# Keys on the queries' path, residual sums on GpSimd, and the router behind the first expert chunk

**Profile.** The page is one execution under the profiler, slowest core; times in us unless marked ns, Lnnn a source line. Parts: engine busy times, 40 slices in busy tenths (PEclk is TensorE's granted clock), DMA queues, the critical chain, the costliest instruction groups (busy, mean ns, idle before and its releaser), DMA issues.

```text
span 128.4 us, 2125 instructions
## 1 busy us (share of the span) xinstructions
PE 119.5 (93%) x698; PEld 100.0 (78%) x698; DVE 84.2 (66%) x312; ACT 55.7 (43%) x113; POOL 24.1 (19%) x32
## 2 busy tenths in 40 slices
PE   6996999999999968999999999999999968899990
PEld 6385979988898867988988989889989867757530
DVE  0868899485649984766676697738457989684010
ACT  3568415856135223253431151791411704874602
POOL 1434713504150068000000030000000114030000
PEclk9999959999999999999999999999999999999999
DMA  3999120031200000000000000000000000000022
GB/s 116 325 325 352 55 87 0 5 123 27 95 0 8 0 0 0 0 3 5 0 0 0 0 0 5 0 0 3 0 0 5 0 0 0 0 0 0 0 82 82
DMA packets 3467, 5.46 MB, mean 43 GB/s; under 512 B 385, under 2 KB 1665, under 8 KB 3458
## 3 DMA queue, kind: packets, MB, share of 16 engines
q1 hardware_dynamic: 3456, 5.34, 12.6%
q10 hardware_dynamic: 2, 0.00, 0.0%
HBM read 4.82 MB, written 0.52 MB: 42 GB/s over the span
## 4 chain that ended last, share of the span: by engine, by line
PE 84%; DVE 7%; issue 3%; ACT 2%; POOL 2%; ACTq 0%; DVEq 0%; POOLq 0%
PE expert_ps L1053 19%; PE gate_ps L1018 6%; PE gate_ps L1019 6%; PE val_ps L1021 6%; PE val_ps L1018 6%; PE val_ps L1019 6%; PE gate_ps L1021 6%; PE expert_ps L1136 3%; PE side L1136 3%; PE val_ps L912 2%; PE expert_ps L912 2%; DVE ln_stats L564 2%; PE gate_ps L929 1%; PE gate_ps L917 1%; DVE x L737 1%
## 5 line engine op out<-in xcount | busy, mean ns | idle before, releaser
L448 ACT ACTIVATE silu_g<-gate_ps 128x512 f32<-128x512 f32 x32 | 19.0, 597 | 44.2 <-PE gate_ps L1021 38.5
L1053 PEld LDWEIGHTS expert_ps<-w_sb,gated 128*128 128x128 f32 x256 | 31.0, 192 | 2.6 <-DVE x L737 1.2
L1053 PE MATMUL expert_ps<-w_sb,gated 128*128 128x128 f32 x256 | 31.3, 275 | 1.0 <-DVE x L737 1.0
L726 DVE TENSOR_TENSOR gated<-val_ps,silu_g 128x512 f32<-128x512 f32 x32 | 22.1, 690 | 11.2 <-PE val_ps L1021 8.8
L310 POOL TENSOR_TENSOR ln_rstd<-ln_var,neg_half_power 128x2 f32<-128x2 f32 (+1 forms) x12 | 10.3, 854 | 77.0 <-DVE ln_var L571 76.9
L737 DVE SCALAR_TENSOR_TENSOR x<-expert_ps,route,x 128x128 f32<-128x128 f32 x56 | 15.8, 344 | 9.1 <-PE expert_ps L1053 6.6
L1018 PE MATMUL gate_ps<-xn_hi,w_lo 128*128 128x512 f32 x32 | 14.0, 438 | 1.3 <-issue 1.3
L1019 PE MATMUL val_ps<-xn_hi,w_hi 128*128 128x512 f32 x32 | 12.7, 396 | 0.0
L1019 PE MATMUL gate_ps<-xn_hi,w_hi 128*128 128x512 f32 x32 | 12.7, 396 | 0.0
L1018 PE MATMUL val_ps<-xn_hi,w_lo 128*128 128x512 f32 x32 | 12.7, 395 | 0.0
L1021 PE MATMUL val_ps<-xn_lo,w_hi 128*128 128x512 f32 x32 | 12.6, 395 | 0.0
(11 more groups left out here) (204 smaller groups left out, 170.3 us busy)
## 6 DMA issues: line engine op xcount, KB each, us to landing
w_raw<-w SPq DMA_DIRECT2D x8, 256.0 KB, 4.5
w_sb<-w SPq DMA_DIRECT2D x8, 128.0 KB, 4.4
x_in<-x SPq DMA_DIRECT2D x2, 256.0 KB, 3.2
tw_raw<-ternary_w SPq DMA_DIRECT2D x1, 512.0 KB, 6.4
small<-pack SPq DMA_DIRECT2D x1, 334.0 KB, 3.2
small<-pack SPq DMA_DIRECT2D x1, 274.5 KB, 4.8
out<-q_six SPq DMA_DIRECT2D x1, 256.0 KB, 2.0
out<-q_six SPq DMA_DIRECT2D x2, 128.0 KB, 2.0
```

Source lines behind the costliest of these rows:

```text
L448: nc.scalar.activation(silu_g[n % SG][:, :], gate_ps[n % 2][:, :], ACT.Silu).then_inc(silu_ready, 1)
L726: nc.vector.tensor_tensor(gated[n % SW][:, :], val_ps[n % 2][:, :], silu_g[n % SG][:, :], ALU.mult).then_inc(gated_ready, 1)
L1053: last = nc.tensor.matmul(expert_bank(g, t)[:, t * P:(t + 1) * P], gated[(CHUNKS_PER_EXPERT * g + c) % SW][:, t * P:(t + 1) * P], w2_sb[:, ...
```

**Old kernel.**

| what | before |
|---|---|
| median of three runs | 130.21 us (130.19 to 130.21) |
| profiled execution, its own time | 130.16 us |
| its span in the trace | 128.4 us |
| TensorE (PE) busy | 119.5 us, 93% of the span |
| VectorE (DVE) busy | 84.2 us, 66% |
| ScalarE (ACT) busy | 55.7 us, 43% |
| GpSimd (POOL) busy | 24.1 us, 19% |
| mean granted TensorE clock | 0.987 of full speed |

**Task.**

```python
x = x + L0_xattn(layernorm(x), ctx)      # focused linear attention, 16 heads
x = x + L0_ffn(layernorm(x))             # 8 experts, top 2 by router logits, silu(gate) * val
x = x + L1_xattn(layernorm(x), ctx)      # softmax attention
x = x + L1_ffn(layernorm(x))             # ternary weights, gelu

def focused(x, scale):                   # of queries and keys in L0_xattn
    x = (relu(x) + 1e-6) / softplus(scale)
    return x**3 / norm(x**3) * norm(x)
```

**Patch.** The keys' product is made with channels on partitions (`kT_ps`, 128 x 154), so that bias and 1/softplus enter in one ScalarE instruction as for the queries; cubes are turned back by TensorE, and the sums over channels are matmuls against ones. The two small vectors come by a DMA of their own, and the bias of the values is added by VectorE. The sums `x1 = x_in + att0` move from VectorE to GpSimd. The second layer norm's first half is applied by ScalarE. `xn2_hi` is written before the whole copy `xn2T`, and the remainder for batch 0 is taken from PSUM. The sixth-power sums of part 2 and the router of batch 0 stand behind the first chunk; the product of query weights and keys for the second attention stands behind chunk 6.

```diff
-WARM = [5, 1, 3, 2, 8, 0]
+WARM = [8, 3, 4, 6, 5]
 GpSimd:
+            def x1_add(k):
+                h, t0, t1 = PARTS0[k]
+                pool.wait_ge(att0_read, k + 1)
+                nc.gpsimd.tensor_tensor(x1[h][:, t0:t1, :], x_in[h][:, t0:t1, :], att0[h][:, t0:t1, :],
+                                        ALU.add).then_inc(x1_ready, 1)
             for k in (0, 1):
                 rstd(ln0(k, 0), *PARTS0[k][1:])
+            k_root()
             w1_rest(0)
-            k_root()
             rstd(ln0(2, 0))
+            q_root(0)
             w1_rest(1)
+            q_root(1)
             for k in (0, 1):
-                q_root(k)
+                x1_add(k)
             for k in (0, 1):
                 rstd(ln0(k, 1), *PARTS0[k][1:])
+            pool.wait_ge(ln_ready[ln0(1, 1)], 2)
             w1_rest(2)
             w1_rest(3)
             q_root(2)
             w1_rest(4)
+            x1_add(2)
             rstd(ln0(2, 1))
 ScalarE:
+            def k_first():
+                act.wait_ge(kT_ps_ready, 1)
+                act.wait_ge(sp_ready, 1)
+                nc.scalar.activation(k_relu[:, :], kT_ps[:, 0:B * CTX], ACT.Relu, bias=bias_inv_sp[:, 1:2],
+                                     scale=inv_sp[:, :]).then_inc(k_relu_ready, 1)
+                act.wait_ge(k_relu_ready, 1)
+                nc.scalar.activation(k_sq[:, :], k_relu[:, :], ACT.Square, bias=eps_inv_sp[:, :]).then_inc(k_sq_ready, 1)
+            def ln0_apply(k):
+                h, t0, t1 = PARTS0[k]
+                i = ln0(k, 1)
+                act.wait_ge(ln0_shift_ready, 1)
+                for t in range(t0, t1):
+                    nc.scalar.activation(ln_out[i][:, t, :], x1[h][:, t, :], ACT.Identity, bias=ln0_shift[:, t:t + 1],
+                                         scale=ln_rstd[i][:, t:t + 1]).then_inc(ln_ready[i], 1)
...
             q_square(2)
+            ln0_apply(0)
+            for k in (0, 1):
+                xn2_rounded(k)
             for k in (0, 1):
                 xn2_whole(k)
-            for k in (0, 1):
-                xn2_rounded(k)
-            keep_att0()
+            q_sixth(2)
             for n in range(B * CHUNKS):
                 silu(n)
-                if n == 0:
+                if n == 1:
+                    keep_att0()
                     route_tanh(0)
-                if n in (1, 3, 5, 7, 9):
-                    w_hi(3 + n // 2)
+                if n in (0, 1, 3, 5, 7, 9):
+                    w_hi(2 + (n + 1) // 2)
+                if n == 8:
+                    wqk_read()
 VectorE:
                 last.then_inc(att0_read, 1)
-                dve.wait_ge(att0_read, k + 1)
-                link(nc.vector.tensor_tensor(x1[h][:, t0:t1, :], x_in[h][:, t0:t1, :], att0[h][:, t0:t1, :], ALU.add))
...
+            first_norm_and_softplus(ln0(0, 0), *PARTS0[0][1:])
+            ln_begin(x_in[0], ln0(1, 0), *PARTS0[1][1:])
+            ln_end(x_in[0], ln0(0, 0), *PARTS0[0][1:])
+            keys_cube()
+            ln_end(x_in[0], ln0(1, 0), *PARTS0[1][1:])
+            keys_ratio()
+            values()
+            dve.wait_ge(x_loaded[1], 16)
+            ln_begin(x_in[1], ln0(2, 0))
+            q_third(0)
+            keys_end()
+            kv_mask()
+            att0_begin(0)
+            q_third(1)
+            ln_end(x_in[1], ln0(2, 0))
+            att0_norm(0)
+            att0_begin(1)
+            att0_end(0)
+            att0_norm(1)
+            att0_end(1)
+            for k in (0, 1):
+                dve.wait_ge(x1_ready, k + 1)
+                ln_begin(x1[0], ln0(k, 1), *PARTS0[k][1:])
+            ln0_shift_end(0)
+            q_third(2)
+            ln_end(x1[0], ln0(1, 1), *PARTS0[1][1:])
+            for k in (0, 1):
+                xn2_rest(k)
             for n in range(B * CHUNKS):
                 hidden(n)
                 if n == 0:
+                    route_top(0)
+                if n == 1:
                     route_weights(0)
+                if n == 4:
+                    wq1_centre()
...
 TensorE:
+            def first_chunk_up():
+                pe.wait_ge(xn2_hi_ready, 2)
+                pe.wait_ge(w_lo_ready, 1)
+                pe.wait_ge(k_relu_ready, 1)
+                pe.wait_ge(k1T_ready, 1)
+                both = ((gate_ps[0], FFN, gate_ready), (val_ps[0], 0, val_ready))
+                for ps, col, _done in both:
+                    nc.tensor.matmul(ps[:, :], w1_lo[:, 0, col:col + P], xn2_hi[0][:, :], start=True, stop=False)
+                    nc.tensor.matmul(ps[:, :], w1_hi[:, 0, col:col + P], xn2_hi[0][:, :], start=False, stop=False)
+                pe.wait_ge(xn2_lo_ready, 2)
+                for ps, col, done in both:
+                    nc.tensor.matmul(ps[:, :], w1_hi[:, 0, col:col + P], xn2_lo[0][:, :], start=False, stop=True).then_inc(done, 1)
...
-            sum_sixths(2)
-            keep_warm(val_ps[1], WARM[5])
-            router(0)
             for n in range(B * CHUNKS):
-                chunk_up(n)
+                if n == 0:
+                    first_chunk_up()
+                    sum_sixths(2)
+                    router(0)
+                else:
+                    chunk_up(n)
                 if n % CHUNKS_PER_EXPERT == 1 and n >= 3:
                     expert_down(n // CHUNKS_PER_EXPERT - 1)
+                if n == 6:
+                    ctx1_wq_keys()
```

More of the change, by code:

```diff
@@ L53 @@
 _at = 0
-for _name, _width in (("scale_bq", 2), ("ctxT", B * CTX), ("Wkv0", 2 * C), ("ident", C), ("Wq0", C),
-                      ("Wkv1", 2 * C), ("Wq1T", C), ("WrT", EXPERTS), ("b1", FF1_CHUNKS), ("b2", 1),
+for _name, _width in (("ctxT", B * CTX), ("Wkv0", 2 * C), ("ident", C), ("Wq0", C),
+                      ("Wkv1", 2 * C), ("Wq1T", C), ("WrT", EXPERTS), ("b1", FF1_CHUNKS), ("bv", C), ("b2", 1),
                       ("kv_mask", KV_COLS), ("iota", EXPERTS)):
@@ L60, with build @@
 FIRST_COLS = PACK["Wq0"][1]
-ROW_COLS = B * 2 * C
-def build(nc, x, pack, rows, w1, w2, ternary_w, out):
+def build(nc, x, pack, vecs, w1, w2, ternary_w, out):
     f32, f32r, u32 = mybir.dt.float32, mybir.dt.float32r, mybir.dt.uint32
@@ L82, in build @@
         small = sb("small", [P, PACK_COLS])
-        row_sb = sb("row_sb", [1, ROW_COLS])
+        vec = sb("vec", [P, 3])
         w1_raw = sb("w1_raw", [P, RAW, 2 * FFN])
@@ L113, in build @@
         inv_sp = sb("inv_sp", [P, 1])
-        inv_diag = sb("inv_diag", [P, C])
         eps_inv_sp = sb("eps_inv_sp", [P, 1])
[L116 to L122, removed]
+        bias_inv_sp = sb("bias_inv_sp", [P, 2])
+        k_relu = sb("k_relu", [P, B * CTX])
+        k_sq = sb("k_sq", [P, B * CTX])
+        k_cube = sb("k_cube", [P, B * CTX])
+        k_six = sb("k_six", [P, B * CTX])
         k_rec = sb("k_rec", [CTX, B])
@@ L159, in build @@
         xn2_lo = per_half("xn2_lo", [P, N_TOK], f32r)
+        ln0_shift = sb("ln0_shift", [P, TILES])
         top8 = per_half("top8", [P, TILES, 8])
@@ L206, in build @@
         xn2T_ps = [side0, side1, side0]
-        logits_ps = [val_ps[1], side1]
+        kT_ps, v_ps, k_turn_ps, wqk_ps = gate_ps[0], gate_ps[1], expert_ps[1], side1
+        logits_ps = [side0, side1]
         ff_ps = [[gate_ps[0], gate_ps[1], expert_ps[1], side1], [val_ps[0], val_ps[1], gate_ps[0], gate_ps[1]]]
-        small_in, rest_in, rows_in, tw_in = sem("small_in"), sem("rest_in"), sem("rows_in"), sem("tw_in")
+        small_in, rest_in, vecs_in, tw_in = sem("small_in"), sem("rest_in"), sem("vecs_in"), sem("tw_in")
         x_loaded = [sem(f"x_loaded_{h}") for h in range(B)]
@@ L215, in build @@
         ones_set, powers_set, v_ones_set = sem("ones_set"), sem("powers_set"), sem("v_ones_set")
-        inv_diag_ready, inv_row_ps_ready = sem("inv_diag_ready"), sem("inv_row_ps_ready")
+        kT_ps_ready, k_relu_ready, k_sums_ready = sem("kT_ps_ready"), sem("k_relu_ready"), sem("k_sums_ready")
+        ln0_shift_ready, x1_ready = sem("ln0_shift_ready"), sem("x1_ready")
         sp_ln_ready, sp_ready = sem("sp_ln_ready"), sem("sp_ready")
-        kv_ps_ready, kv_read = sem("kv_ps_ready"), sem("kv_read")
-        k_div_ready, k_sq_ready, k_cube_ready, k_six_ready = (
-            sem("k_div_ready"), sem("k_sq_ready"), sem("k_cube_ready"), sem("k_six_ready"))
+        v_ps_ready, kv_read = sem("v_ps_ready"), sem("kv_read")
+        k_sq_ready, k_cube_ready, k_six_ready = sem("k_sq_ready"), sem("k_cube_ready"), sem("k_six_ready")
         k_ratio_ready, k_factor_ready, k_feat_ready = (
@@ L357, in softplus @@
             def softplus():
-                act.wait_ge(small_in, 16)
-                a, _b = PACK["scale_bq"]
-                nc.scalar.activation(sp_abs[:, :], small[:, a:a + 1], ACT.Abs).then_inc(act_chain, 1)
+                act.wait_ge(vecs_in, 16)
+                nc.scalar.activation(sp_abs[:, :], vec[:, 0:1], ACT.Abs).then_inc(act_chain, 1)
                 act.wait_ge(act_chain, 1)
@@ L365, in softplus, with k_sixth @@
```

(177 more changed lines are left out.)

54 lines of the change are left out of this document (6 added, 48 removed).

**Effect.** Slower: a run takes 3.6% more time than it did.

| what | before | after |
|---|---|---|
| median | 130.20 us (130.08 to 130.21) | 134.83 us (134.74 to 135.01) |
| profiled execution, its own time | 130.16 us | 134.74 us |
| its span | 128.4 us | 133.0 us |
| VectorE busy | 84.2 us | 84.8 us |
| GpSimd busy | 24.1 us | 26.8 us |

The kernel is slower: 1.0359 times the time before, 95% interval 1.0341 to 1.0377. The forecast was 128.5 us.

A forecast was written before the change was run, and what follows sets the result against it. VectorE was taken to limit the time before the expert chunks, TensorE from there on. Terms: -1.5 (second chunk earlier) + 0.3 (added product) - 0.7 (loop wait) = -1.9, less a little slack: 128.5 us, range 127.3 to 130.0.

The forecast's parts named there:

- The keys arrive 0.6 us sooner: Path up to the rounded transpose: keys lose a matrix product and the split sums of squares, counted at about 0.6 us.
- The clock, put at nothing in the sum: Half clock in the attention stage cost nothing before; during the first chunks it would give about 131 us; slower kernel 0.14.
- The first chunk at 22.8 us instead of 25.74, so the second chunk 1.5 us earlier: Ahead of the expert chunks: shorter path, with sums and router moved behind the first chunk; second chunk gains about 1.5 us.
- Sums and router between the first chunk and the second, 1.7 us: Sixth-power sums (0.8 us) and router (0.9 us) still stand between the first two chunks, so not all is gain.
- The added product, 0.3 us: Inside the loop: the product of folded query weights and keys is added, 0.3 us at full clock.
- 0.7 us from the wait in the loop: TensorE's 1.3 us wait before a chunk: late layer-norm root comes about 0.7 us sooner with the residual add off VectorE.

**Why the prediction was wrong.**

The forecast was 128.5 us, with a slower kernel given a chance of 0.14; the kernel took 134.8 us.

**Main cause, shown.** Two losses in the attention stage make up the whole 4.6 us by which the kernel is slower than before. (1) GpSimd's weight-remainder subtractions run beside VectorE instructions that they hold up: a variance sum took 1.13 us instead of 0.17, four normalising instructions 2.06 instead of 1.11. Moving just the first two subtractions behind the layer norm put both durations back and took the kernel from 134.83 to 132.06 us. (2) The granted TensorE clock is at half from 12.7 to 23 us, against 16 to 19.4 before. Filling both idle stretches of TensorE with passes over ones on top of the move brought it to 130.17 us, with 8 of 10 runs at full clock. The two edits together give 4.7 us back, and what is left of the change is level with the old kernel, ratio 0.9999 (0.9971 to 1.0026). They overlap: with the stretches filled and the subtractions left in place it was 133.20 us, so the move is worth 2.8 to 3.0 us and the filling 1.6 to 1.9, each somewhat by way of the other (the late keys are what lengthens TensorE's first idle stretch, 2.2 us instead of 1.2).

What neither loss explains is that the kernel without them is no faster than the old one, where 1.7 us of gain were forecast; that is the third step below. The added passes stand on the chain themselves (ten matmuls of them took 2.34 us in a run in which the clock had fallen), so they may hide a part of that gain; no run separates this.

On (1) the Trainium skill, "SBUF — State Buffer", section "Who interferes with whom", says that VectorE and GpSimd share a pair of ports as an exclusive lock, and that a VectorE instruction in a two-port mode (a tensor-scalar operation can be one) or with two SBUF inputs waits for a GpSimd instruction or makes it wait, whichever began first. The traces agree in both directions: 1.13 us instead of 0.17 where the subtraction had begun 0.16 us earlier, and a GpSimd root of 1.20 us instead of 0.71 where the VectorE cube had begun 0.11 us earlier.

On (2) the Trainium skill, "TensorE: Matmul & The Clock Gate", Part 1, says that activity releases the clock and that the moment varies from run to run. The runs here show such a variation in whether the clock fell in the attention stage: with the subtractions moved and the idle stretches filled, the same program took 129.94 to 130.51 us at a mean clock of 1.0 and 131.53 to 131.74 at 0.987.

Step by step:

- *The keys arrive 0.6 us sooner.* They did not: the key features were done at 12.52 us before and after. With the first two subtractions moved they were done at 11.58 us, 0.9 us sooner. The mechanism was right, and a GpSimd subtraction, whose effect on VectorE the forecast put at nothing, ate the gain. This is the first failed step: instructions were costed one by one, not by what the new order runs beside them.
- *The clock, put at nothing in the sum.* This is the second failed step. That it could fall was named as the way to a slower kernel, but as a fall during the first chunks, at about 131 us. It fell far earlier, and "it cost nothing" held only for the old kernel, whose runs had a median of 130.11 us at a mean clock of 0.995 to 1.0 (15 runs) and of 130.25 us at 0.983 to 0.987 (18 runs). VectorE was busy for 90 to 93% of each microsecond there, which suggests that it set the pace. In the new order TensorE's transposes, sums, products and projection stand on the chain, and each took up to twice as long (head sums 1.23 us instead of 0.76).
- *The first chunk at 22.8 us instead of 25.74, so the second chunk 1.5 us earlier.* This is the third failed step. The sum was loose: with the 1.7 us of sums and router that stay between the two chunks, these places give 1.2 us. The first chunk began at 29.05 us, and at 25.9 in a run with the collisions gone and the clock at half for only some 3 us. The forecast left out batch 1's query work: on ScalarE its relu and square stand ahead of batch 0's normalising, on VectorE its cube, on TensorE its sums and products. The shift that ScalarE normalises with was ready at 23.8 us, and ScalarE applied it at 25.5. It also left out five passes over ones that the change put ahead of batch 0's transposes: they began 0.9 us after the last normalised tile was ready (26.86 to 27.72 us), with 0.1 us before.
- *Sums and router between the first chunk and the second, 1.7 us.* Right: 0.79 and 0.90 us in the chain. What is moved behind the first chunk is not saved.
- *The added product, 0.3 us.* Right: 0.26 us in the chain.
- *0.7 us from the wait in the loop.* It was 0.2 (1.3 to 1.1 us). Without the residual add VectorE was idle for 0.72 us ahead of an expert's sum that waits for TensorE and stands ahead of the layer norm, so the root came hardly sooner.

Left open: what costs the gain that was forecast and did not come, 1.7 us, with both losses gone. The passes ahead of the transposes held the first chunk's path up by 0.9 us in that kernel too (23.73 to 24.60 us), which is an estimate of their part from the trace; no run leaves them out. Putting batch 1's projection ahead of a waiting product on TensorE did not bring it (132.46 us, against 132.06 with the subtractions moved alone), and taking batch 1's query work off the path of the first chunk on all three engines was not tried.

**What to carry to other kernels.**

When a reorder moves work between engines, lay GpSimd's long instructions against VectorE's in the new order: a 1.3 us subtraction beside a 0.17 us instruction on the critical chain costs a microsecond. A clock loss that was nearly free while another engine set the pace is not free once TensorE stands on the chain, so look for new idle stretches of TensorE in the new order. Passes over ones that fill such a stretch belong where nothing on the chain waits behind them: here five of them held a transpose up by 0.9 us. Work moved behind the first chunk is not saved where the loop is bound by the same engine; only waiting that disappears counts.

**What the runs showed of the hardware that was not expected.**

- The clock fell right after TensorE's idle stretch from 10.4 to 12.6 us. With the subtractions moved the stretch ended at 11.6 us; the clock held through it and still fell at 15 us, although TensorE had been at work in between with head sums, sums of squares and sixths and an attention product (90 to 100% of each microsecond from 12 to 15). In the run with the stretches filled that lost the clock it fell at 14.9 us, with TensorE busy through all of that microsecond. That a profile shows TensorE busy did not mean that the clock would hold.
- Filling the stretches with passes over ones made the clock likely, not certain: full in 8 of 10 runs with the subtractions moved, and 1.5 us lost in the other two. With the subtractions left in place and more passes, none of four runs had a mean clock of 1.0.
